# Shorter GpSimd instructions, expert biases as contraction rows, and scalings moved to ScalarE in a fused three-block kernel

**Trace summary.** The page is one execution under the profiler, slowest core; times in us unless marked ns, Lnnn a source line. Parts: engine busy times, 40 slices in busy tenths (PEclk is TensorE's granted clock), DMA queues, the critical chain, the costliest instruction groups (busy, mean ns, idle before and its releaser), DMA issues.

```text
span 189.2 us, 2932 instructions
## 1 busy us (share of the span) xinstructions
PE 166.4 (88%) x1002; PEld 143.4 (76%) x1002; DVE 142.7 (75%) x307; ACT 97.0 (51%) x238; POOL 90.5 (48%) x112
## 2 busy tenths in 40 slices
PE   7599399999999964999999999955999997899973
PEld 5486176588788842888988979944899996899963
DVE  0559969697667775295688264999799999999983
ACT  2126016777778730483889343950258667353600
POOL 3499993666475294050654930490025735630000
PEclk9999789999999997599999999995599999699999
DMA  5940032017900008000000180040062807040001
GB/s 170 305 139 0 2 111 52 29 49 239 402 21 0 0 14 277 3 2 0 0 5 0 12 279 3 0 156 10 0 206 88 291 9 285 0 126 0 3 0 42
DMA packets 5966, 15.76 MB, mean 83 GB/s; under 512 B 1272, under 2 KB 3264, under 8 KB 5952
## 3 DMA queue, kind: packets, MB, share of 16 engines
q1 hardware_dynamic: 5664, 15.12, 24.3%
q10 hardware_dynamic: 288, 0.45, 0.7%
HBM read 14.62 MB, written 0.96 MB: 82 GB/s over the span
## 4 chain that ended last, share of the span: by engine, by line
PE 51%; DVE 34%; issue 7%; ACT 4%; DMA 2%; DVEq 0%; ACTq 0%
DVE parts L852 6%; PE bank L1051 6%; PE bank L1262 5%; DVE wsplit L919 4%; PE bank L1150 4%; DVE parts L854 4%; PE bank L931 3%; DVE acc L613 3%; PE bank L1039 3%; PE bank L1024 3%; PE bank L1286 3%; DVE lnw L758 2%; DVE x L903 2%; DVE acc L610 2%; PE bank L1119 2%
## 5 line engine op out<-in xcount | busy, mean ns | idle before, releaser
L321 POOL TENSOR_TENSOR wsplit<-wraw,wsplit 128x768 fp32r<-128x768 f32 (+2 forms) x18 | 36.0, 2024 | 39.3 <-ACT wsplit L388 39.3
L1262 PE MATMUL bank<-xparts,wsplit 128*128 128x256 f32 x240 | 33.6, 300 | 0.1
L1286 PE MATMUL bank<-wsplit,parts 128*128 128x384 f32 x96 | 29.6, 375 | 3.6 <-DVE parts L854 3.6
L1262 PEld LDWEIGHTS bank<-xparts,wsplit 128*128 128x128 f32 x240 | 32.0, 206 | 0.8 <-issue 0.7
L562 ACT ACTIVATE attn<-bank,cols 128x256 f32<-128x256 f32 x48 | 20.0, 473 | 17.0 <-PE bank L1262 17.0
L388 ACT ACTIVATE wsplit<-wraw 128x1536 fp32r<-128x1536 f32 (+1 forms) x16 | 21.2, 1328 | 13.1 <-PE bank L1287 12.5
L1287 PE MATMUL bank<-wsplit,parts 128*128 128x192 f32 x96 | 24.7, 257 | 0.0
L308 POOL TENSOR_TENSOR attn<-relt 128x256 f32<-128x256 f32 x24 | 18.6, 800 | 12.2 <-DVE nmax L702 8.6
L1286 PEld LDWEIGHTS bank<-wsplit,parts 128*128 128x128 f32 x96 | 18.9, 197 | 4.2 <-issue 4.1
L854 DVE TENSOR_TENSOR parts<-attn,parts 128x512 fp32r<-128x512 f32 x24 | 19.7, 820 | 0.8
L1287 PEld LDWEIGHTS bank<-wsplit,parts 128*128 128x128 f32 x96 | 19.3, 201 | 0.0
(11 more groups left out here) (186 smaller groups left out, 332.4 us busy)
## 6 DMA issues: line engine op xcount, KB each, us to landing
wraw<-in_wexp SPq DMA_DIRECT2D x8, 768.0 KB, 5.2
wraw<-in_wexp SPq DMA_DIRECT2D x8, 576.0 KB, 4.0
cst<-in_cst SPq DMA_DIRECT2D x1, 544.0 KB, 7.5
rel_products<-ubuf SPq DMA_DIRECT2D x2, 248.0 KB, 2.0
wqkv<-in_wqkv SPq DMA_DIRECT2D x1, 432.0 KB, 5.7
cst<-in_cst ACTq DMA_DIRECT2D x1, 376.5 KB, 4.5
w1cat<-in_w1cat SPq DMA_DIRECT2D x1, 336.0 KB, 6.8
wout<-in_wout SPq DMA_DIRECT2D x1, 288.0 KB, 3.1
```

The costliest lines, as they stand in the source:

```text
L321: pool.tensor_tensor(w[:, 1, a:b], wraw[0:p, e % 2, a:b], w[:, 0, a:b].bitcast(fp32), ALU.subtract).then_inc(S[done], 1)
L1262: last = mm(halves(UP_BANK[u % 4], TOK)[:, i, :], wt, x[:, :], start=(n == 0), stop=(n == len(terms) - 1))
L1286: mm(y, h_hi[:, e % 2, hh, t], w[:, :, c], start=(hh == 0), stop=False)
```

**Starting point.**

| what | us |
|---|---|
| time, median of 2 runs | 192.86 (191.26 to 194.45) |
| the profiled execution's own time | 191.09 |
| its span | 189.2 |
| TensorE busy | 166.4 (88%) |
| VectorE busy | 142.7 (75%) |
| ScalarE busy | 97.0 (51%) |
| GpSimd busy | 90.5 (48%) |
| mean granted TensorE clock, span | 0.936 |
| the same, 130 to 142 us | 0.68 |
| GpSimd subtracting weights, 18 instructions | 36.0, each 2.02 |
| VectorE casts of the hidden layer, 24 instructions | 15.0, each 0.63 |

**Reference program.**

```python
# block 1: group norm, qkv, depthwise 3x3 on q, k, v, layer norm over each head of 16
q = layer_norm(dwconv3x3(q, w_pool_q), g_q, b_q)        # k and v alike, 12 heads
attn = softmax(q * scale @ k.T + rel_h + rel_w)
x = x + (attn @ v + q) @ w_proj.T + b_proj
# block 2: layer norm, 8 heads, content and relative position logits
t = t + softmax(content_logits + pos_logits) @ v @ Wout + bout
# block 3: layer norm, gate with the top 2 of 8 experts, all experts computed
for e in range(8):
    h = relu(xr @ w1[e].T + b1[e])                      # 192 -> 768
    y = h @ w2[e].T + b2[e]                             # 768 -> 192
    out = out + tok_w[:, e:e + 1] * y
```

**Change tried.**

- GpSimd: the zeroing of the value tiles is cut in pieces (4 x 1024 columns ahead of the taps, 8 x 256 behind), weight subtractions go in pieces of 256 columns, the subtractions of the first expert start behind the layer norm, and the position weights are built behind the first attention's biases.
- The first bias of each expert is no longer added by ScalarE: GpSimd lays the biases out as columns, TensorE transposes them, they are split in high and low, and two one-row transfers per expert put them into spare rows of the low weights (rows 64 and up of the 64-row rest), which meet rows of ones.
- ScalarE writes the high hidden part with relu straight from PSUM, VectorE subtracts it from max(PSUM, 0). A hidden bank is free once VectorE has read it.
- The sum over experts starts from the residual; the bias sum comes before the last expert.
- Four of nine taps of the first TensorE convolution and four of the five scalings are ScalarE's. VectorE's order of taps and TensorE's order of projections change.
- One filler fewer in heads 0 and 1, one before and one behind the last centring.

```diff
@@ GpSimd
+            def zero_values(a, b, step):
+                for at in range(a, b, step):
+                    pool.memset(parts[:, at:at + step].bitcast(fp32), 0.0).then_inc(S["vpad_zeroed"], 1)
+            zero_values(0, ZERO_EARLY, 1024)
...
-                for tap in range(9):
+                for tap in range(9 if i else POOL_TAPS):
...
-            pool.memset(parts[:, 0:2 * VP].bitcast(fp32), 0.0).then_inc(S["vpad_zeroed"], 1)
+            zero_values(ZERO_EARLY, 2 * VP, 256)
...
             def low_part(e, a, b, p, done):
                 w = wsplit[0:p, e % 2]
-                pool.tensor_tensor(w[:, 1, a:b], wraw[0:p, e % 2, a:b], w[:, 0, a:b].bitcast(fp32), ALU.subtract).then_inc(S[done], 1)
+                for c in range(a, b, PIECE):
+                    d = min(c + PIECE, b)
+                    pool.tensor_tensor(w[:, 1, c:d], wraw[0:p, e % 2, c:d], w[:, 0, c:d].bitcast(fp32), ALU.subtract).then_inc(S[done], 1)
...
-            split_first(0)
+            pool.wait_ge(S["wpos_built"], 2 * HEADS1)
+            zero_low(0)
+            pool.wait_ge(S["ln_xn"], TT)
+            split_w1(0)
@@ SyncE
+            def bias_rows(e):
...
+                for r in (ROW_HI, ROW_LO):
+                    sp.dma_start(wsplit[r:r + 1, e % 2, 1, W_B:W_DOWN].bitcast(fp32), brow[r + e:r + e + 1, :].bitcast(fp32)).then_inc(S[f"bias_in{e % 2}"], 16)
@@ ScalarE
+            for tap in range(POOL_TAPS, 9):
+                act.activation(tapw[:, 0, tap, :], centre, ACT.Copy, scale=conv_col(PE_CONV[0], tap)).then_inc(S["taps_act"], 1)
...
+            def affine(dst, n, T, done):
+                act.wait_ge(S["nrm_done"], n + 1)
+                act.activation(dst[:, :], nrm[T][:, :], ACT.Identity, scale=conv_col(T, 10), bias=conv_col(T, 11)).then_inc(S[done], 1)
...
-                    for i in range(2):
-                        c = C_B1 + e * HT + 2 * j + i
-                        act.activation(hfull[:, e % 2, 2 * j + i, :], halves(UP_BANK[u % 4], TOK)[:, i, :], ACT.Relu,
-                                       bias=cols[:, c:c + 1]).then_inc(S["hfull_done"], 1)
+                    act.activation(h_hi[:, e % 2, 2 * j:2 * j + 2, :], halves(UP_BANK[u % 4], TOK), ACT.Relu).then_inc(S["hhi_done"], 1)
@@ VectorE
-                    dve.tensor_copy(h_hi[:, e % 2, 2 * j:2 * j + 2, :], hfull[:, e % 2, 2 * j:2 * j + 2, :]).then_inc(S["hhi_done"], 1)
                     dve.wait_ge(S["hhi_done"], u + 1)
-                    dve.tensor_tensor(h_lo[:, e % 2, 2 * j:2 * j + 2, :], hfull[:, e % 2, 2 * j:2 * j + 2, :],
-                                      h_hi[:, e % 2, 2 * j:2 * j + 2, :].bitcast(fp32), ALU.subtract).then_inc(S["hlo_done"], 1)
+                    dve.scalar_tensor_tensor(h_lo[:, e % 2, 2 * j:2 * j + 2, :], halves(UP_BANK[u % 4], TOK), 0.0,
+                                             h_hi[:, e % 2, 2 * j:2 * j + 2, :].bitcast(fp32), ALU.max, ALU.subtract).then_inc(S["hlo_done"], 1)
@@ TensorE
             project(0)
             project(1)
+            project(3)
             convolve(0, range(9)).then_inc(S["centred"], 1)
-            project(3)
...
-                    keep_warm(2 if h < 2 else 1, ident, cst0[:, 0:TOK], PT_BANK[h % 2])
+                    keep_warm(1, ident, cst0[:, 0:TOK], PT_BANK[h % 2])
...
+            pe.wait_ge(S["u_act"], 1)
+            keep_warm(1, ident, cst0[:, 0:TOK], PT_BANK[0])
             centred(4)
             score0(0)
+            keep_warm(1, ident, cst0[:, 0:TOK], PT_BANK[0])
             variance(4, 4)
...
                     if u >= 4:
-                        pe.wait_ge(S["hfull_done"], 2 * (u - 3))
+                        pe.wait_ge(S["hlo_done"], u - 3)
...
-            down(0)
-
+            for e in range(2, EXPERTS):
+                down(e - 2)
+                up(e)
             pe.wait_ge(S["tokw_done"], 1)
+            pe.wait_ge(S["hlo_done"], HT // 2 * (EXPERTS - 1))
             for it in range(TT):
-                last = tr(bank[3][0:EXPERTS, it * 128:(it + 1) * 128], tokw[:, it, :], ident)
+                last = tr(bank[B2_BANK][0:EXPERTS, it * 128:(it + 1) * 128], tokw[:, it, :], ident)
             last.then_inc(S["tokwT_ps"], 1)
-            up(2)
-            down(1)
-            for e in range(3, EXPERTS):
-                up(e)
-                down(e - 1)
+            down(EXPERTS - 2)
+            bias_sum()
             down(EXPERTS - 1)
```

More of the change, by code:

```diff
@@ L24 @@
 HT = HID // 128
+VCOLS = 2 * TT * HEADS0 * 128
+ZERO_EARLY = 4096
+N_ZERO = ZERO_EARLY // 1024 + (VCOLS - ZERO_EARLY) // 256
+PIECE = 256
+POOL_TAPS = 5
+W1_PIECES = HID // PIECE
+W2_PIECES = -(-HT * CH // PIECE)
 W_B, W_DOWN, W_ALL = HID, 2 * HID, 2 * HID + HT * CH
@@ L66, in build @@
         xtok = sb("xtok", 128, TT, CH)
-        wqkv = sb("wqkv", KC, NK, 3 * CH)
+        wqkvbuf = sb("wqkv", 128, NK * 3 * CH)
+        wqkv = wqkvbuf[0:KC, :].rearrange("p (k c) -> p k c", k=NK)
+        brow = wqkvbuf[:, 0:HID].bitcast(fp32r)
         cst0, cst1 = sb("cst0", 128, N_CST0), sb("cst1", 128, N_CST1)
@@ L79, in build @@
         xparts = sb("xparts", 128, 2 * HEADS1 * PAIR, dt=fp32r)
-        xA_hi, xA_lo, xB_hi, xB = (xparts[:, i * TOK:(i + 1) * TOK] for i in range(4))
+        xA_hi, xA_lo, xB = (xparts[:, i * TOK:(i + 1) * TOK] for i in range(3))
         parts = sb("parts", 128, 2 * TT * HEADS1 * TOK, dt=fp32r)
@@ L152, in build @@
         qblk = sb("qblk", 128, NB, HEADS1, IB)
+        before_q = qblk[:, :, :, :].rearrange("p b h i -> p (b h i)")
+        xnT = before_q[0:KC, 0:NK * TOK].rearrange("p (k n) -> p k n", k=NK)
         after_rel = ubuf
@@ L198, in build, with summed @@
         RF_BANK = [0, 6, 7, 4]
+        BROW_BANK = [0, 7]
         UP_BANK = [4, 5, 6, 7]
+        B2_BANK = UP_BANK[(HT // 2 * EXPERTS) % 4]
+        def summed(e):
+            return 2 * TT * e + (e == EXPERTS - 1)
         names = ["xT", "cst0", "wqkv", "cols", "xtok", "rows", "relx", "wp", "w1cat", "cst1", "wout", "gate", "b2"]
         ld = {n: sem(f"ld_{n}") for n in names}
-        ld_w = [sem(f"ld_w_{e}") for e in range(EXPERTS)]
-        ld_w2 = [sem(f"ld_w2_{e}") for e in range(EXPERTS)]
+        ld_w = [sem(f"ld_w_{i}") for i in range(2)]
+        ld_w2 = [sem(f"ld_w2_{i}") for i in range(2)]
         S = {n: sem(n) for n in (
-            "eps_set vpad_zeroed v1p_zeroed pads_zeroed wlow_zeroed taps_built kscale_done rcbm_done wpos8_done wpos_built xb_done x1b_done "
+            "eps_set vpad_zeroed v1p_zeroed pads_zeroed wlow_zeroed taps_built taps_act kscale_done rcbm_done wpos8_done wpos_built xb_done x1b_done "
             "gn_stats gn_aggr gn_steps gn_grp gn_log gn_rstd gn_xn "
@@ L251, in _ @@
             sp.dma_start(b2[:, :], b2_d).then_inc(ld["b2"], 16)
+            def bias_rows(e):
+                if e >= 2:
+                    sp.wait_ge(S["up_done"], HT // 2 * (e - 1))
+                else:
+                    sp.wait_ge(S["wlow_zeroed"], e + 1)
+                    sp.wait_ge(S["brow_lo"], 2)
+                for r in (ROW_HI, ROW_LO):
+                    sp.dma_start(wsplit[r:r + 1, e % 2, 1, W_B:W_DOWN].bitcast(fp32), brow[r + e:r + e + 1, :].bitcast(fp32)).then_inc(S[f"bias_in{e % 2}"], 16)
             for e in range(EXPERTS):
+                if e == 2:
+                    bias_rows(0)
                 if e >= 2:
-                    sp.wait_ge(S["w1_lo"], 2 * (e - 1))
-                sp.dma_start(wraw[:, e % 2, 0:W_DOWN], wexp_d[e][:, 0:W_DOWN]).then_inc(ld_w[e], 16)
+                    sp.wait_ge(S["w1_lo"], 2 * W1_PIECES * (e - 1))
+                sp.dma_start(wraw[:, e % 2, 0:W_DOWN], wexp_d[e][:, 0:W_DOWN]).then_inc(ld_w[e % 2], 16)
                 if e in (2, 3):
-                    sp.wait_ge(S["w2_loP"], e - 1)
+                    sp.wait_ge(S["w2_loP"], W2_PIECES * (e - 1))
                 if e >= 4:
                     sp.wait_ge(S["w2_loD"], e - 3)
-                sp.dma_start(wraw[:, e % 2, W_DOWN:W_ALL], wexp_d[e][:, W_DOWN:W_ALL]).then_inc(ld_w2[e], 16)
+                sp.dma_start(wraw[:, e % 2, W_DOWN:W_ALL], wexp_d[e][:, W_DOWN:W_ALL]).then_inc(ld_w2[e % 2], 16)
+                if e == 2:
+                    bias_rows(1)
+                if e >= 2:
+                    bias_rows(e)
             for it in range(TT):
-                sp.wait_ge(S["ysum_done"], 1 + 2 * TT * (EXPERTS - 1) + 2 * (it + 1))
+                sp.wait_ge(S["ysum_done"], summed(EXPERTS - 1) + 2 * (it + 1))
                 sp.dma_start(out_d[:, it, :], ysum[:, it, :]).then_inc(S["stored"], 16)
@@ L288, in _ @@
             pool.tensor_tensor(xb[:, :, :], xtok[:, :, :], bproj, ALU.add).then_inc(S["xb_done"], 1)
[L290 to L297, removed]
+            pool.memset(bcols[:, :, :], 0.0).then_inc(S["bcols_done"], 1)
+            pool.wait_ge(S["bcols_done"], 1)
+            for r in (ROW_HI, ROW_LO):
```

(75 more changed lines are left out.)

66 lines of the change are left out of this document (30 added, 36 removed).

**Effect.** The kernel now needs 13.0% less time.

The changed kernel takes 167.33 us (median of 11 runs, 166.03 to 171.77), the kernel before, run beside it, 191.76 us (10 runs). The ratio is 0.8703, 95% interval 0.8672 to 0.8734; 0.8703 x 191.76 us is 166.9 us, 24.9 us less. The forecast was 172.5 us with a range of 167 to 180: the right direction, but the gain too small.

What follows compares the result with a forecast made beforehand. The prediction took a chain through TensorE and VectorE, with VectorE held by long GpSimd instructions, as the bound. Gains of 21.8 us less 1.8 gave net 20 us from 192.86; it predicted 172.5 us, range 167 to 180.

Steps and rivals of the forecast that it cites:

- GpSimd in pieces leaves VectorE stalls of one piece each: VectorE beside GpSimd: with GpSimd's work cut in pieces of 256 columns, VectorE still stalls, a piece each time.
- the start, the fillers and the layer norm with its clock: Before the experts: early stage 3.3 us, one filler fewer in two heads 0.5, layer norm 4.0, faster projections 2.0.
- the extra projection: Early stage: TensorE starts its first convolution a projection later; counted within the early stage's 3.3 us.
- Forecast for the gate: Gate, bias sum moved to the end: 4.6 us idle time, 1.2 fewer waiting matmuls, 2.9 third expert's layers at low clock.
- Forecast for the steady experts: Steady experts: VectorE loses three 0.42 us casts per expert, removing TensorE's idle time except the end's 3.2 us: 3.3 us.
- Forecast against the gain: Costs against the gain: pieces' remaining stalls, single-row bias loads, hidden banks freed by VectorE instead of ScalarE: 1.8 us.
- The strongest way to no gain: Experts: banks waiting for VectorE stop TensorE, lower clock loses the start's 10 us: 193 us; within 2% given 0.03.

**Why the direction was right and the size too small.**

The main cause of the gain is that TensorE no longer waits for VectorE in the experts, and most of that is the hidden layer, which is now split straight from PSUM. The experts took 76.3 us of the profiled span and now take 61.8: 14.5 of the 24.4 us. In the old kernel the casts and subtractions of the hidden layer took up to 2.07 and 2.23 us beside GpSimd, for 0.42 and 0.69 alone. The new hidden path and the bias sum moved to the end took the old kernel by themselves to 0.9415 (0.9322 to 0.9509) of its time, 11.2 us; with the old hidden path put back alone, the changed kernel went from 0.8703 to 0.9234 (0.8945 to 0.9524) of the time before, 10.2 us.

The second cause is when GpSimd's work runs: the old kernel with the same long GpSimd instructions moved away from the tap and the layer norm took 0.9630 (0.9542 to 0.9718), 7.1 us. Cutting GpSimd's instructions in pieces of 256 columns is third: in the old kernel alone it took 0.9898 (0.9667 to 1.0129), no gain clear of noise. The changed kernel with long instructions took 0.9061 (0.8869 to 0.9253), 6.9 us more, but part of this is order and not length, as its whole memset also stood behind the taps: its first scores came at 34.7 us for 31.3.

Point by point:

- Forecast: GpSimd in pieces leaves VectorE stalls of one piece each. This step failed for the tap and the layer-norm scalings, which have one SBUF tensor as input. With pieces alone the tap took 5.11 us behind 24 memsets of 0.26 us, and the two scalings 4.86 us behind 11 pieces. They wait for the end of the run. The change is free of these waits because the memsets end at 14.34 us and the tap starts at 16.03, and the subtractions begin behind the scalings. For the two-input steps of the gate it held, all but one: 0.69 to 0.78 us beside pieces, 1.8 beside long instructions, and one step of 2.8. It held for the casts too, 0.95 us for 0.42, though they have one input. The Trainium skill, page "SBUF — State Buffer", section "Who interferes with whom", says that a VectorE instruction in a two-port mode (tensor_scalar can enter one) and a GpSimd instruction lock each other out for a whole instruction, and that two SBUF inputs meet only a GpSimd instruction that reads SBUF. This case agrees on who waits: eight taps with two inputs from SBUF, most of them beside a memset of 5.21 us, took 4.13 us together, 0.52 each, and the one-input tap behind them waited. How long was more than one instruction for the tap and the scalings: no turn came to them between 24 GpSimd instructions in a row, while a cast got its turn behind one.
- Forecast for the start, the fillers and the layer norm with its clock: 3.3 + 0.5 + 4.0 + 2.0 = 9.8 us. Measured: up(0) starts at 103.0 for 112.9 us, 9.9 less. The parts fit as well: 3.6 us up to the first scores, 4.3 from there to the projections of the layer norm, 2.0 behind them. The sums were right though the reason was not, so the agreement is luck as far as the reason goes: with pieces alone in the old kernel up(0) came 2.6 us later than before, and with the work only moved and uncut the first scores came at 31.1 us (before 34.9, after 31.3) and the projections at 66.6 (before 74.6, after 66.7). The taps and scalings given to ScalarE and the extra projection show no gain of their own there.
- Forecast for the gate: 8.7 us (idle time, bias sum, and the low clock behind them). Measured from the start of down(0) to that of down(1): 16.3 us before, 7.0 after, 9.3 less. The forecast counted five gate steps of 1.8 us; the trace of the old kernel has four (1.81 to 1.86), and the fifth took 0.21 (the sum used the measured idle time of 4.58 us, so this did not enter it). Here it took all three parts: in the old kernel with pieces and the late sum TensorE still waited 4.0 us for hidden parts, with the new hidden path and the late sum 3.1 for a bank, and in the changed kernel with the old hidden path 3.7; with the whole change it did not wait.
- Forecast for the steady experts: 3.3 us, from 47.20 us of length, 40.68 busy and 3.2 for the end, at TensorE's 7.2 us per expert. This term was mis-sized, the first of the two terms of the sum that failed: from the start of down(1) to the end it was 51.0 us and is 46.0, 5.0 less. The idle time fell from 6.5 us to 2.9, about as forecast; what the sum left out is that the busy time fell too (44.5 to 43.1), because the clock behind the waits for hidden parts went up (0.74 from 162 to 168 us in the old kernel, 1.00 throughout now). The expert takes 6.96 us (VectorE's adds at 127.68 and 134.64), not 7.2.
- Forecast against the gain: 1.8 us for the pieces' stalls, the bias loads and hidden banks freed by VectorE. Also mis-sized, the second term that failed: TensorE has no wait at all from up(0) to the end, and the start lost nothing either. This 1.8, 1.7 for the steady experts, 0.6 for the gate and 0.1 for the start are 4.2 of the 4.3 us by which the forecast 20.0 and the measured 24.3 (9.9 + 0.1 for the first layers + 9.3 + 5.0) differ.
- Forecast of the time: 172.5 us, where 192.86 less 20.0 is 172.9. The starting point, a median of two runs, was 1.1 us above the 191.76 measured since. The 5.6 us from 172.5 down to 166.9 are this 1.1 and the 4.9 by which the gain of 24.9 passed 20.0, less the 0.4 of rounding down.
- The strongest way to no gain was VectorE's banks stopping TensorE in every expert. VectorE is busy for 32.05 of 46.00 us in the changed kernel and stops nothing; with GpSimd's long instructions it stopped TensorE once in the experts, for 1.5 us, at clock 1.00. With the old hidden path it did stop TensorE at the gate, for 3.7 us, and the clock fell to 0.50 behind it, but not in every expert.

What stays open: the parts overlap, so their single gains (11.2, 7.1 and about 2.0 us) need not add up to 24.9. The intervals of the put-back runs are several us wide, as each rests on few runs. How much of the hidden path's gain is the 24 casts that are gone and how much that the subtraction no longer waits for GpSimd was not separated, and in the old kernel the new hidden path was only run together with the late bias sum. The bias rows in the contraction were not run by themselves (the old kernel with the new hidden path leaves the experts' first biases out, so their cost is only known to be hidden in the whole change); the taps and scalings on ScalarE and the changed fillers were not run by themselves.

**What to carry to other kernels.**

When a VectorE instruction takes several times as long as its likes, lay GpSimd's timeline beside it and move the GpSimd work into a stretch where VectorE waits for something else; cut it only where two-input VectorE steps or casts must overlap with it. An intermediate that one engine writes to SBUF for another to cast and subtract is worth reading from PSUM directly: here it removed 24 casts and every wait of the hidden layer for GpSimd. An idle gap of TensorE costs its length and can cost several us at the lower clock behind it (here, behind 4.8 idle us, 8.0 us, the bias sum among them, for 3.6), so a gap is priced with what the trace shows behind it.

**What was not expected of the hardware.**

- Cutting GpSimd's work does not let every VectorE instruction in. A TENSOR_SCALAR of fp32 from SBUF took 5.11 us behind 24 memsets of 128 x 256 (6.12 us together), with none of them letting it pass; two-input instructions from SBUF passed after one GpSimd subtraction of 128 x 256 (0.72 us), and so did the cast of 128 x 512 from SBUF (0.95 us for 0.42). What sets the cast apart from the tap is open. One two-input step of 128 x 128 waited 2.8 us in both kernels with pieces put into the old order, and why it did is open.
- VectorE instructions with one input in PSUM took the same time beside GpSimd and without it: the hidden layer's 128 x 512 step 0.68 us on average with pieces (x24, 681 ns) and 0.68 with long instructions (680 ns), where the old one, both inputs in SBUF, averaged 0.82 and rose to 2.2.
- Equal waits of TensorE did not have equal effects on the clock. In the old kernel with GpSimd's work moved, a wait of 2.12 us was followed by a granted clock of 0.63 over 80 to 84 us (one level is 1.2 GHz, read as 0.5, the other 2.4); in the changed kernel with long instructions a wait of 2.13 us at the same place was followed by 1.00 over 88 to 96 us. Why is open.
